# Two tiles of the fifth table scanned instead of three, another order of copies and masks, and products of zeros at the start

**Profile.** One profiled execution on the slowest core, in us unless ns is written; L12 is line 12 of the kernel. 1 busy time (PEld: TensorE's weight loads), 2 busy tenths in 40 slices (PEclk: granted clock), 3 DMA queues, 4 the chain that ended last, 5 costly groups with the idle time before them and its releaser, 6 DMA issues.

```text
span 499.1 us, 9739 instructions
## 1 busy us (share of the span) xinstructions
PE 479.9 (96%) x2325; PEld 415.9 (83%) x2325; DVE 305.1 (61%) x357; ACT 103.7 (21%) x176; POOL 349.1 (70%) x373
## 2 busy tenths in 40 slices
PE   2999999999999999999999999999999999999876
PEld 1988888888888888888888888888888888888655
DVE  5859666658656566567566666567566566657300
ACT  4702211123001212113001212212011122221211
POOL 5777777777777777777777777777777777777100
PEclk9999999999999999999999999999999999999965
DMA  7973434444522444433433433346334434337400
GB/s 186 215 169 29 65 27 67 64 66 65 102 29 29 64 66 64 66 65 59 72 29 27 66 64 66 64 67 101 29 28 66 63 36 58 30 27 25 14 2 1
DMA packets 23887, 30.39 MB, mean 61 GB/s; under 512 B 11403, under 2 KB 13477, under 8 KB 23830
## 3 DMA queue, kind: packets, MB, share of 16 engines
q0 software_dynamic: 11776, 12.08, 30.1%
q1 hardware_dynamic: 10460, 17.29, 12.8%
q10 hardware_dynamic: 1594, 0.39, 0.5%
HBM read 29.71 MB, written 0.01 MB: 60 GB/s over the span
## 4 chain that ended last, share of the span: by engine, by line
PE 83%; ACTq 6%; issue 4%; DVE 3%; ACT 2%; DMA 1%; SPq 0%; DVEq 0%
PE pick_ps L628 64%; PE h_ps L707 10%; ACTq L314 5%; PE xt_ps L686 4%; PE h_ps L628 2%; PE spread_ps L716 1%; ACTq L308 1%; DMA table<-L_rec_sparse_tables_dram 1%; ACT xt_ps L564 1%; DVE low L397 1%; DVE picked L418 1%; PE spread_ps L622 1%; ACT high L553 1%; DVE mask L406 1%; ACT xt L572 0%
## 5 line engine op out<-in xcount | busy, mean ns | idle before, releaser
L358 POOL DMA_INDIRECT x<-L_rec_sparse_tables_dram,field_rows x320 | 302.1, 944 | 97.7 <-issue 97.4
L628 PE MATMUL pick_ps<-high,mask 128*128 128x448 f32 x910 | 337.6, 372 | 3.1 <-ACT high L553 2.1
L628 PE MATMUL pick_ps<-low,mask 128*128 128x448 f32 x910 | 332.7, 366 | 0.0
L418 DVE TENSOR_TENSOR picked<-pick_ps,one_hot 128x448 f32<-128x448 f32 x130 | 121.5, 943 | 128.9 <-PE pick_ps L628 128.1
L628 PEld LDWEIGHTS pick_ps<-high,mask 128*128 128x128 f32 x910 | 171.4, 188 | 17.8 <-ACT high L553 2.3
L628 PEld LDWEIGHTS pick_ps<-low,mask 128*128 128x128 f32 x910 | 171.5, 188 | 12.5
L572 ACT COPY xt<-xt_ps 128x512 f32<-128x512 f32 (+1 forms) x56 | 32.2, 575 | 325.5 <-PE xt_ps L686 210.6
L426 DVE TENSOR_REDUCE x_kept<-picked 128x64 f32<-128x896 f32 x67 | 72.5, 1085 | 2.1
L406 DVE TENSOR_TENSOR mask<-spread_ps,held 128x896 fp32r<-128x896 f32 x66 | 71.3, 1081 | 0.0
L707 PE MATMUL h_ps<-xt,w 128*128 128x512 f32 (+1 forms) x116 | 62.8, 625 | 0.0
L397 DVE TENSOR_TENSOR low<-xt_ps,high 128x448 fp32r<-128x448 f32 x65 | 40.3, 620 | 30.6 <-ACT xt_ps L564 30.6
(11 more groups left out here) (53 smaller groups left out, 84.0 us busy)
## 6 DMA issues: line engine op xcount, KB each, us to landing
x_kept<-L_rec_sparse_tables_dram SPq DMA_DIRECT2D x1024, 0.2 KB
table<-L_rec_sparse_tables_dram SPq DMA_DIRECT2D x35, 392.0 KB
x_kept<-L_rec_sparse_tables_dram ACTq DMA_DIRECT2D x640, 0.2 KB
x<-L_rec_sparse_tables_dram,field_rows POOLq DMA_INDIRECT x320, 3.4
table<-L_rec_sparse_tables_dram SPq DMA_DIRECT2D x20, 52.5 KB
w<-in_L_rec_W_dram SPq DMA_DIRECT2D x1, 896.0 KB, 8.8
table<-L_rec_sparse_tables_dram SPq DMA_DIRECT2D x15, 56.0 KB
x<-in_L_rec_user_emb_dram,pair_rows POOLq DMA_INDIRECT x16
```

The lines of the kernel that those rows point to most:

```text
L358: nc.gpsimd.indirect_dma_start(out=to, out_offset=None, in_=source, in_offset=bass.IndirectOffsetOnAxis(ap=rows, axis=0), element_offset=o ...
L418: nc.vector.tensor_tensor(picked[n % 2][:, :, s].rearrange("p e s -> p s e"), banks_of(n)[k][:, :half].rearrange("p (s e) -> p s e", e=emb ...
L628: return nc.tensor.matmul(banks_of(n)[b][:, :half], mask[n % MASKS][:, k, :], part[i % PARTS][:, b * half:(b + 1) * half], start=(k == 0 a ...
```

**Starting point.**

- time, median of 3 runs: 502.53 us (500.38 to 503.06)
- the profiled execution's own time: 500.91 us
- its span: 499.1 us
- TensorE busy: 479.9 us (96%), 2,325 matmuls
- VectorE, ScalarE, GpSimd busy: 305.1, 103.7, 349.1 us
- granted TensorE clock, mean: 0.978
- the same, from 480 us on: 0.50

**Computes.**

```python
B, NUM_SPARSE, EMB = 2048, 26, 64        # HIDDEN = 128, MLP_IN = 28 * 64 = 1792
ue = user_emb[user_ids]                  # table 125000 x 64, float32
ie = item_emb[item_ids]                  # table 125000 x 64
se = jax.vmap(lambda t, idx: t[idx], in_axes=(0, 1), out_axes=1)(sparse_tables, sparse_features)
se = se.reshape(se.shape[0], -1)         # 26 tables of 12500 x 64
concat = jnp.concatenate([ue, ie, se], axis=-1)
h = jax.nn.relu(concat @ W1 + b1)
return jax.nn.sigmoid(h @ W2 + b2)
```

**Change tried.** The fifth table is scanned for two tiles and copied for 14; the ScalarE queue takes six tiles in blocks of 16 copies. The shares of copies on the SyncE queue are now given out in full by the time of the last table load (`load_beside[-1]` is 57, where the divisor was `len(scan)`, 67), and none follows it. The jobs left for the end are sorted anew. VectorE makes three masks ahead of the first low parts. TensorE multiplies zeros (into a bank that is overwritten later) twice before the ids are there and twice after they are spread. In code:

```diff
--- before.py
+++ after.py
@@ -25,12 +25,12 @@
 
 
 SCANS = [25, 24, 23, 22, 21]
-LAST_TILES = 3
+LAST_TILES = 2
 
 
 SINGLE_FIELD = 21
-SP_TILES, ACT_TILES = 8, 5
-SP_ROWS, ACT_ROWS = 16, 8
+SP_TILES, ACT_TILES = 8, 6
+SP_ROWS, ACT_ROWS = 16, 16
 
 
 REACH = 14
@@ -95,7 +95,7 @@
     copy_beside = [n for n in range(MASKS, len(scan) - 6) if n not in frees]
 
     split_beside = {i: n for n, slices in split_at.items() for i in slices}
-    load_beside = [split_beside.get(i - LOADS, 0) for i in range(tables * SLICES)] + [len(scan)]
+    load_beside = [split_beside.get(i - LOADS, 0) for i in range(tables * SLICES)]
 
     def fields_of(c):
         return [per_chunk * c - 2 + n for n in range(per_chunk)]
@@ -128,7 +128,7 @@
             after[n].append(len(jobs))
             jobs.append(may[0][2])
             now += GROUP_US
-    ready.sort(key=lambda r: (r[0], r[1]))
+    ready.sort(key=lambda r: (r[2][2] == 1, r[1] == len(scan), r[0]))
     left = range(len(jobs), len(jobs) + len(ready))
     jobs += [r[2] for r in ready]
     alone = [j for j, job in enumerate(jobs) if job[2] == 1]
@@ -216,6 +216,7 @@
         table_loaded = [sem(f"table_loaded_{r}") for r in range(LOADS)]
         pair_rows_ready = sem("pair_rows_ready")
         field_rows_ready = sem("field_rows_ready")
+        zeros_ready = sem("zeros_ready")
         index_step = sem("index_step")
         scan_step = sem("scan_step")
         scan_ready = sem("scan_ready")
@@ -296,6 +297,9 @@
             return ([pick_ps[1]] + [h_ps[q] for q in others])[alone.index(j)]
 
 
+        nothing = picked[0][:].rearrange("p e s -> p (e s)")[:, :TOGETHER * P]
+
+
         sums = table[0][:, :TOGETHER * P]
 
         row_bytes = emb * 4
@@ -343,7 +347,7 @@
 
                     if done == 0:
                         sp.wait_ge(offsets_ready, DMA_INC)
-                    end = shares * load_beside[i + 1] // len(scan)
+                    end = shares * load_beside[min(i + 1, tables * SLICES - 1)] // load_beside[-1]
                     for n in range(done, end):
                         row_copies(sp, mybir.EngineType.SP, n * SP_ROWS, SP_ROWS)
                     done = end
@@ -425,6 +429,8 @@
                 dve.wait_ge(picked_read, 2 * read_place(n) + 2)
                 nc.vector.tensor_reduce(place(SCANS[a], t), picked[n % 2][:], AXIS.X, ALU.add).then_inc(selected, 1)
 
+
+            nc.vector.memset(nothing, 0.0).then_inc(zeros_ready, 1)
             dve.wait_ge(pair_loaded, 2 * DMA_INC)
             wrapped(pair_ids[:], wrap_pairs[:], vocab, 0)
             nc.vector.tensor_scalar(pair_rows[:], wrap_pairs[:], 0.0, float(vocab - 1), ALU.max, ALU.min).then_inc(pair_rows_ready, 1)
@@ -450,10 +456,10 @@
             dve.wait_ge(scan_step, 6)
             nc.vector.tensor_scalar(reach_of[:], reach_b[:], MAGIC, None, ALU.subtract).then_inc(scan_ready, 1)
             masks(0)
+            masks(1)
+            masks(2)
             low_part(0, 0)
-            masks(1)
             low_part(0, 1)
-            masks(2)
             low_part(1, 0)
             masks(3)
             low_part(1, 1)
@@ -717,10 +723,19 @@
                 if (first, count) == finished[-1]:
                     mm.then_inc(raw_ready, 1)
 
+            def idle_work():
+
+                nc.tensor.matmul(h_ps[2][:], nothing[:, :P], nothing, start=True, stop=True)
+
+            pe.wait_ge(zeros_ready, 1)
+            idle_work()
+            idle_work()
             pe.wait_ge(scan_ready, 1)
             pe.wait_ge(eye_ready, 1)
             for m in range(MASKS):
                 spread(m)
+            idle_work()
+            idle_work()
             scan_first()
             spread(MASKS)
             pe.wait_ge(w1_loaded, DMA_INC)
```

**Outcome.** Slower: a run takes 3.7% more time than it did.

The changed kernel takes 520.93 us (median of 4 runs, 519.37 to 521.92) where the kernel before takes 502.29 us; the ratio is 1.0374, 95% interval 1.0335 to 1.0413. It is slower by 18.6 us.

The account below looks back on a forecast made before the run. It took TensorE, busy almost without a break, and the equally full SyncE queue to bound the kernel. Last slice ready at 481 to 482 us, remaining tiles and sums until 496, ending 14: span 510, plus 1.8, 512 us, range 504 to 521.

Parts of the forecast that it names:

- the sum behind the late load: After the last table load: low part at 481 to 482 us, tile 64 at 487, tile 65 at 494, sums 496, span 510.
- The last slice is asked for at about 476 us: SyncE queue: 160 copies (64.45 us) now ahead of the fifth table's last load, moving its issue from 409.80 to about 476 us.
- TensorE stands idle for over 20 us: Near the scan's end: TensorE needs the late last slice for both remaining tiles, idles over 20 us, returns at half clock.
- the lateness from ScalarE's 128 further copies: ScalarE during the scan: 128 more copies, 52 us of issuing, may make the scan 10 us late.
- hides under the same wait: The scan's 10 us lateness from ScalarE was to disappear within TensorE's wait for the last slice.
- The ending takes 14 us: After VectorE's sums at 496 us: turn, product, four single tiles and store, 14 us with the clock mostly back.
- If SyncE issues faster than it seems and the loads keep their places, about 487 us: Rival: scanned tile, 4.7 us wait and part of the half-clock tail go, about 487 us; faster had chance 0.10.

**Why the prediction was right in its cause and wrong in its size.**

The prediction was that the kernel gets slower, 512 us, because the SyncE queue is full and the change puts all its row copies ahead of the last table load. The direction and the cause held; of the loss it had 9.5 us where 18.6 were measured (520.93 against 502.29 us). The step that failed is the sum behind the late load: the ending, put at 14 us, took 20.2, and the last slice was ready 3.9 us later than forecast. These two are the whole 10.1 us by which the profiled span (520.1 us) missed the forecast (510). One step more was wrong and changed nothing at the end: TensorE was to wait over 20 us for the last slice, and it had lost most of that time long before.

**The main cause.** In the kernel before SyncE issues 1,024 row copies and the last 24 table loads from 33.6 us until 476.7 us, back to back; the copies take 0.40 us each to issue (160 in 64.45 us). Before the change 160 of them stand behind the last table load, which goes out at 409.80 us; after it they stand in front, and the load goes out at 479.20 us, with the rest of one tile, a whole tile and all of the ending behind it. Changing these two lines alone in the kernel before made it 524.58 us, 22 us slower than the 502.41 us beside it. Taking them back in the changed kernel left it 9.8 us slower than the kernel before beside it (510.97 against 501.14 us) instead of 18.6. Taking them back where ScalarE's copies were as few as before gave 20.6 us (521.67 to 501.11 us). And with the new order kept, 256 copies fewer on the SyncE queue gave some 35 us (521.67 to 486.35 us).

**"The last slice is asked for at about 476 us".** Nearly right: the forecast's own sum gives 476.7 us, and the load went out at 479.20, 2.5 us later. Of these, 1.8 are the queue's first copy, which starts at 35.46 us instead of 33.63. From the load to the low part took 6.2 us (3.67 of them the landing), so the low part was there at 485.4 us, not 481.5. That is the 3.9 us.

**"TensorE stands idle for over 20 us" for that slice.** It waited 7.4 us. The step missed is that TensorE had lost its lead before: 20.2 us of idle time between 40 and 420 us against 0.1 us. The forecast had put the lateness from ScalarE's 128 further copies at 10 us; with the old order of loads and those copies it is 21.0 us. This did not change the end, as the forecast said it wouldn't ("hides under the same wait"): with one tile of ScalarE's fetched by one DMA of neighbouring rows in place of 128 copies (not the rows that the ids name), and the new order kept, the kernel took 521.67 us. Idle time there is paid once, by whichever queue is later: ScalarE's lateness alone gives 510.97 us, SyncE's order alone (ScalarE relieved) 521.67 us, both 520.93 us.

**"The ending takes 14 us".** This term was sized too small: from the end of the sums on VectorE (499.95 us) to the end of the span it took 20.2 us, 6.2 more, the larger part of the miss.

```profile
498.86 1.09 DVE L430 TENSOR_REDUCE x_kept<-picked 128x64 f32<-128x896 f32 x1
```

The forecast named no rows for it; the pieces, read one by one, are four turns and five products until 506.4 us, a relu and the products with the last weights until 509.2, carried sums until 510.3, and four single tiles until 518.0. Only the smaller part is clock: the granted clock was 1.00 from 490 to 510 us and 0.50 behind it (the row below: 510 to 520.1 us, us, busy of PE, PEld, DVE, ACT, POOL, clock, DMA share, GB/s).

```profile
510.00:520.10 10.10, 6.16 (x22) 4.18 (x20) 0.00 (x0) 2.47 (x9) 0.00 (x0) 0.50 0.02 2
```

The same work can be read at the higher clock in the changed kernel with fewer copies on both queues (three of the 14 copied tiles fetched by one DMA of neighbouring rows each). There the granted clock was 0.99 or more until 480 us, the four single tiles took 5.7 us (475.5 to 481.2 us) instead of 7.5, and the whole ending, from 465.16 us to the end of the span at 483.4, took 18.2 us. So 14 us was 4.2 too small even with the clock back, and some 2 us are the lower clock.

```profile
464.07 1.09 DVE L430 TENSOR_REDUCE x_kept<-picked 128x64 f32<-128x896 f32 x1
```
```profile
480.00:483.40 3.40, 0.71 (x3) 0.50 (x2) 0.00 (x0) 0.64 (x2) 0.00 (x0) 0.50 0.05 7
```

The Trainium skill, in "TensorE: Matmul & The Clock Gate", section "Part 1: The HAM clock gate", says that the array runs at half its clock by default and that activity releases it. The traces agree where the waits are long. Behind the 4.7 us wait of the kernel before the granted clock is 0.50, the lower of the two levels (1.2 GHz), from 480 us on. Behind the 7.4 us wait of the changed kernel, which ends at 485.4 us, it is 0.55 from 485 to 490 us and 1.00 from 490 us on. With fewer copies on both queues, without such a wait, it is 0.99 from 470 to 480 us. Why the changed kernel fell to the lower level 10 us before its end, and the one with fewer copies only 3.4 us before its end in the same chain, no run here shows.

**"If SyncE issues faster than it seems and the loads keep their places, about 487 us".** This was the way to the other side. Its two conditions belong together, and the figure came out when the queue had less to issue: with two tiles of SyncE's and one of ScalarE's fetched by one DMA of neighbouring rows each, and everything else of the change left in, the kernel took 486.35 us. The places of the loads alone are not enough. With the loads in their places and ScalarE relieved the kernel took 501.11 us, because TensorE then waited 11.9 us for the last row copies, which were issued until 478.83 us; in the kernel before, with the same 1,024 copies, the queue was issuing them until 476.7. So the full queue kept some 15 us (501.11 against 486.35 us) of what the change had in it. The start alone brought TensorE to its last wait 4.4 us sooner, and the kernel took 501.88 us against 501.14, no difference. How much of the 15 us belongs to the scanned tile and the start, and how much to the 4.7 us wait and the lower clock behind it, which the kernel before would lose as well with fewer copies, no run shows: the kernel before was not run with fewer copies.

The Trainium skill, in "DMA: Bandwidth & Descriptors", section "Issuing engines are not separate DMA queues", says that DMAs from several engines save only the sequencer's time for issuing, and calls that time usually small relative to the DMA itself. Here the measurement says otherwise: the 16 DMA engines are busy to 43% between 40 and 420 us, while the issuing of copies of 256 bytes fills the whole SyncE queue.

What stays open: why TensorE is idle for some 4.6 us between 40 and 420 us in the changed kernel with the old order and ScalarE relieved (375.44 us busy) where the kernel before has 0.1; ScalarE's blocks of 16 copies instead of 8 may be it, and no run has tried them alone. Nor was the new sorting of the jobs left for the end tried by itself.

**What to carry to other kernels.**

A queue that only issues DMAs shows up in no busy time; add up its issue durations over the span, and where they come to the span, treat it like an engine that is full. In a full queue an item moved ahead moves every item behind it by its own length, so put last what has the least work behind it (here some of the row copies, not the table load), and don't expect anything saved elsewhere to reach the end until the queue itself is shorter. When a forecast has a tail, size it from the single rows of the old tail, not as one round figure.

**What the runs showed of the hardware.**

Row copies with an address from a register cost 0.40 us of the issuing queue each (160 in 64.45 us on SyncE), the same on ScalarE in blocks of 8 (16 in 6.48 us). On ScalarE one block of 16 took 5.34 to 5.94 us of issuing in the changed kernel, with a longer gap in front of it (0.73 us at 271.6 us, where the kernel before has some 0.26). Behind the start's products of zeros the scan's first matmuls (128 columns by 448) are faster: from 8.9 us on they follow each other at some 0.20 us, in the changed kernel and in the kernel before with the new start alone, where in the kernel before they are some 0.37 us apart until 15.3 us. The granted clock of the profile stands at 1.00 from 8 to 10 us in the kernel before and in the changed one, so it does not show this difference.
